# Projection loops written out, the diagonal mask of the maxima moved to VectorE, two spare weight buffers for the gate, values taken in pairs

## The edit

- Projection: the loops over the steps are written out on every engine. Of the weights, 3 pieces are split ahead of the first step, and the others inside it, one or two between its tiles. The second step's input is loaded earlier, the zero padding is stored earlier, and the work on the output weights moves to later tiles in the first step.
- Maxima: the product that adds the diagonal mask is gone. VectorE adds the mask and takes the maximum in one instruction for each head, which writes the masked scores back to PSUM. Banks without the diagonal keep the one reduction.
- Order: a batch of two units of values is awaited (BATCH 2) before TensorE turns to narrow products while wide work is at hand. The costs in the ordering function follow the new masking.
- Finish: two of the gate's seven weight sets have places of their own. One buffer of the combinations is shared with another.

```diff
-BATCH, LEAD, ROW_DELAY = 1, 8000, 4
+BATCH, LEAD, ROW_DELAY = 2, 8000, 4
...
-MAX_FIXED, MAX_COLUMN = 68.0, 1.04
+MAX_FIXED, MAX_COLUMN, MASK_FIXED = 68.0, 1.04, 90.0
...
+def read_time(bank):
+
+    parts = len(bank["heads"]) if bank["mask"] == "diagonal" else 1
+    return parts * (MAX_FIXED + (MASK_FIXED if bank["mask"] == "diagonal" else 0)) + MAX_COLUMN * bank_columns(bank)
...
-        masked = {None: 0, "diagonal": P * len(item["heads"]), "late queries": QH * BLK}[item["mask"]]
+        masked = {None: 0, "diagonal": 0, "late queries": QH * BLK}[item["mask"]]
...
-            dve = max(dve, pe + AFTER_PE) + MAX_FIXED + MAX_COLUMN * bank_columns(m)
+            dve = max(dve, pe + AFTER_PE) + read_time(m)
...
-        def for_all_steps(eng, body):
-            with eng.Fori(0, NCH - 1) as r:
-                body(r, False)
-            body(NCH - 1, True)
+        def for_all_steps(body):
+            for r in range(NCH):
+                body(r, r == NCH - 1)
+
+
+        def pieces_at(r, s, i):
+
+            if step_of(r, s):
+                return ()
+            return (EARLY + i,) if i < TT else (EARLY + TT + 2 * (i - TT), EARLY + TT + 2 * (i - TT) + 1) if i < TT + 3 else ()
+
+        def out_load_at(r, s):
+            return 0 if step_of(r, s) else 3
+
+        def out_parts_at(r, s, f):
+            return [j for j in range(PARTS) if f == (2 + j if step_of(r, s) else (5, 5, 6, 6, 7, 8, 9)[j])]
+
+        def out_sums_at(r, s):
+            return 2 if step_of(r, s) else 4
...
+                if n == STAGES:
+
+                    sp.wait_ge(zeroed, 2)
+                    for part in range(2):
+                        sp.dma_start(q_parts[part, N_KV, :, 0:S], zero16[:, 0:NCH, :].rearrange("p a b -> p (a b)")).then_inc(pad_stored, 16)
+                        sp.dma_start(k_parts[part, N_KV, :, 0:S], zero16[0:HD, 0:NCH, :].rearrange("p a b -> p (a b)")).then_inc(pad_stored, 16)
+                    sp.dma_start(v_parts[N_KV, 0], zero32[:, 0:N_KV // 2, :].rearrange("p a b -> p (a b)")).then_inc(pad_stored, 16)
...
-            with pool.Fori(0, NCH) as r:
+            for r in range(NCH):
...
+            load_x(0, 1)
             for k in range(KC):
                 if k in SPLIT_AT:
                     split_weights(SPLIT_AT.index(k))
                 split_xt(0, 0, k)
-            load_x(0, 1)
-            for n in range(EARLY, len(pieces)):
-                split_weights(n)
-            for i in range(2):
-                act.wait_ge(xt_stored[i], STORED0 + 16 * KC // 2)
             act.wait_ge(small_loaded, 64)
             act.wait_ge(pad_stored, PADS)
-            act.wait_ge(w_lo_done, len(pieces))
...
+                        for n in pieces_at(r, s, i):
+                            split_weights(n)
+                        if f == 0 and step_of(r, s) == 0:
+
+                            for a in range(2):
+                                act.wait_ge(xt_stored[a], STORED0 + 16 * KC // 2)
...
+                        for piece in pieces_at(r, s, n):
+                            split_weights(piece)
...
-                        if s == 0 and not last:
+                        if n == 0:
...
+        mask_wide = sb("mask_wide", [P, PSUM_BANK], BF16)
...
+            nc.vector.memset(mask_wide[:, 0:PSUM_BANK - P], 0.0)
+            nc.vector.tensor_copy(mask_wide[:, PSUM_BANK - P:PSUM_BANK], mask_q[:, :]).then_inc(set_up, 1)
             dve.sem_inc(max_read, MAX0)
-            dve.wait_ge(set_up, 5)
+            dve.wait_ge(set_up, 6)
...
+                if bank["mask"] == "diagonal":
+
+                    dve.sem_inc(diagonals, 1)
+                    for i, h in enumerate(heads):
+                        col = h * TILES + t % TILES
+                        last = nc.vector.tensor_tensor_reduce(src[:, i, :], src[:, i, :], mask_wide[:, PSUM_BANK - w:PSUM_BANK],
+                                                              1.0, LOWEST, ALU.add, ALU.max,
+                                                              accum_out=partial[slot][:, c, bank["seg"], col:col + 1])
+                    last.then_inc(max_read, 1)
+                    return
...
-                if bank["mask"] == "diagonal":
-                    mms.append((whole[:, :, w - P:w], ident_bf[:, :],
-                                mask_q[:, :].unsqueeze(1).to_broadcast([P, len(bank["heads"]), P])))
-                elif bank["mask"] == "late queries":
+                if bank["mask"] == "late queries":
...
-    RAWS, SUMS, INS = 2, 2, 3
+    RAWS, SUMS, INS, SPARES = 2, 2, 3, 2
...
-        w_spare = sb("w_spare", [P, KU, 2, OUTW], F16)
+        w_spare = [sb(f"w_spare{i}", [P, KU, 2, OUTW], F16) for i in range(SPARES)]
...
+        def gate_weights(n):
+
+            return w_spare[n][:, :, :, :] if n < SPARES else w_first[:, PRODUCTS[n - SPARES][1], :, :, :]
...
-                to = w_spare if n == 0 else w_first[:, PRODUCTS[n - 1][1], :, :, :]
-                if n:
-                    sp.wait_ge(multiplied, products(QUADS - 1, n))
-                sp.dma_start(to[:, :, :, :].rearrange("p u a d -> p (u a d)") if n == 0 else
-                             to.rearrange("p u a d -> p (u a d)"), w_parts[1, PRODUCTS[n][1]]).then_inc(w_loaded[n], 16)
+                if n >= SPARES:
+                    sp.wait_ge(multiplied, products(QUADS - 1, n - SPARES + 1))
+                sp.dma_start(gate_weights(n).rearrange("p u a d -> p (u a d)"), w_parts[1, PRODUCTS[n][1]]).then_inc(w_loaded[n], 16)
...
-                    load_weights(0)
+                    for n in range(SPARES):
+                        load_weights(n)
                 if q == QUADS - 1:
-                    for n in range(1, PARTS):
+                    for n in range(SPARES, PARTS):
...
-                    act.wait_ge(combined, 6 * (q - 1) + E_AT)
+                    act.wait_ge(combined, 6 * (q - 1) + F_AT)
...
-                combine(p57, SB7, scale, s5)
+                combine(s5, SB7, scale, s5)
...
-                combine(p157, SB1, scale, p57)
+                combine(p157, SB1, scale, s5)
...
-                    if not gate:
-                        weights_at = w_first[:, PRODUCTS[n][1], :, :, :]
-                    elif n == 0:
-                        weights_at = w_spare
-                    else:
-                        weights_at = w_first[:, PRODUCTS[n - 1][1], :, :, :]
+                    weights_at = gate_weights(n) if gate else w_first[:, PRODUCTS[n][1], :, :, :]
```

More of the change, by code:

```diff
@@ L610, in store_xt @@
             def store_xt(r, s, k):
-                first = isinstance(r, int) and step_of(r, s) == 0
+                first = step_of(r, s) == 0
                 sp.wait_ge(xt_hi_done, step_of(r, s) * KC + k + 1)
@@ L631, in _ @@
                     sp.dma_start(table[:, :, :], rope).then_inc(small_loaded, 16)
[L633 to L637, removed]
             def body(r, last):
@@ L651, in body @@
                     for f in range(NF):
-                        if f == 0:
+                        if f == out_load_at(r, s):
                             sp.wait_ge(w_lo_done, len(pieces))
@@ L657, in body @@
                                 sp.dma_start(stages[:, j, :], w_out_v[s, r + j * KU]).then_inc(out_loaded, 16)
-                        if 2 <= f < 2 + PARTS:
-                            j = f - 2
+                        for j in out_parts_at(r, s, f):
                             at = (s * PARTS + j) % 2
@@ L664, in body @@
                         if f == Z_STORE:
+                            sp.wait_ge(z_copied, step_of(r, s) + 2)
                             sp.dma_start(z_parts[:, tokens(r, s)], z_step[s][:, :]).then_inc(z_stored[s], 16)
@@ L678, in body @@
                                              half[f % 2][a * QH * HALF:(a + 1) * QH * HALF, :]).then_inc(r_stored[f % 2], 16)
-            for_all_steps(sp, body)
+            for_all_steps(body)
             sp.wait_ge(b_steps, B_STEPS)
@@ L711, in _ @@
                         made = SUMS0 + step_of(r, s) * 4
-                        if f == 2:
+                        if f == out_sums_at(r, s):
                             pool.wait_ge(out_loaded, 32 * step_of(r, s) + 32)
@@ L717, in _ @@
                                                     ALU.subtract).then_inc(sums_done, 1)
-                        if f == 3:
+                        if f == out_sums_at(r, s) + 1:
                             pool.wait_ge(sums_done, made + 1)
@@ L721, in _ @@
                                                     ALU.subtract).then_inc(sums_done, 1)
-                        if f == 4:
+                        if f == out_sums_at(r, s) + 2:
                             pool.wait_ge(sums_done, made + 3)
@@ L826, in body @@
                     split_rotated(s, NF - 1)
-            for_all_steps(act, body)
+            for_all_steps(body)
         @block.vector
@@ L839, in take_stats @@
             def take_stats(r, s, t):
-                if isinstance(r, int) and step_of(r, s) == 0:
```

(11 more changed lines are left out.)

## What the kernel has to compute

```python
B, S, D = 2, 2048, 1024          # batch, tokens, width; N_KV 8, Q_PER_KV 4, HEAD_DIM 32
xn = _layernorm(x, axis=-1)

qkv = jnp.einsum('bsh,oh->bso', xn, w_qkv) + b_qkv
...
q = _rope(q, cos, sin)
k = _rope(k, cos, sin)
# query block i (of 64) sees key block j <= i if i - j < 16 or (j + 1) % 8 == 0; elementwise causal inside
scores = jnp.einsum('bqhd,bkhd->bhqk', q, k) * SM_SCALE
scores = jnp.where(mask[None, None], scores, jnp.finfo(scores.dtype).min)
probs = jax.nn.softmax(scores, axis=-1)
ctx = jnp.einsum('bhqk,bkhd->bqhd', probs, v).reshape(B, S, HIDDEN)
s = jnp.einsum('bsh,oh->bso', ctx, w_dense) + b_dense
...
H = jnp.einsum('btd,od->bto', xn, W) + b
z = jnp.einsum('btd,dr->btr', xn, A)
# routing weights over 8 experts from H[:, 1::2, :8] and z @ LiMEs.T: softmax, soft top-2, each for two tokens
p_mix = jnp.einsum('bte,er->btr', weights_full, LiMEs)
g = _silu(H + jnp.einsum('btr,ro->bto', z * p_mix, Bmat) * scaling)
out = x + s * g
```

## Baseline

| | |
|---|---|
| median of 3 runs | 2985.14 us (2983.27 to 2986.22) |
| the profiled execution | 2988.72 us, span 2986.9 us |
| TensorE, VectorE, GpSimd, ScalarE busy over the span | 94%, 72%, 57%, 50% |
| mean granted clock of TensorE | 0.969 |
| diagonal-mask products of the maxima (with those of late queries, from the same line) | 894 records |
| VectorE's combination of a PSUM bank with a second operand, 512 columns (L1894) | 688 ns each |
| TensorE's waits in the first 110 us: for VectorE at the fifth projection tile | 16.2 us, once |
| TensorE idle inside the first gate quad | 3.99 and 1.26 us |
| TensorE idle between projection and attention, for the first group's load | 34.2 us |

### One profiled run, no edit

How to read it: one execution, slowest core, us unless ns; L and a number is a source line. 1 busy time by engine, 2 the same in 40 slices (tenths; PEclk the granted TensorE clock), 3 DMA queues, 4 the chain that set the end, 5 groups by cost and what they waited for, 6 DMA issues and landing times. The chain is left out here.

```text
span 2986.9 us, 64972 instructions
## 1 busy us (share of the span) xinstructions
PE 2809.5 (94%) x20799; PEld 1336.0 (45%) x20799; DVE 2149.3 (72%) x3608; ACT 1505.7 (50%) x3241; POOL 1711.3 (57%) x698
## 2 busy tenths in 40 slices
PE   4999999959999999999999999999999699999998
PEld 2555555524444444444444444444444244444443
DVE  5777788668767767777767677677677577657775
ACT  3333333315666666666666666666666333333332
POOL 0323333326787978878978879788789232222222
PEclk8999999978999999999999999999999799999999
DMA  8434443334202220221122022202210233355564
GB/s 276 142 136 142 139 142 118 116 74 133 46 10 43 42 41 11 46 43 23 31 40 46 10 42 42 43 9 46 43 27 28 99 115 107 108 209 218 216 219 180
DMA packets 142842, 268.78 MB, mean 90 GB/s; under 512 B 17249, under 2 KB 58337, under 8 KB 140578
## 3 DMA queue, kind: packets, MB, share of 16 engines
q1 hardware_dynamic: 119458, 214.10, 26.2%
q10 hardware_dynamic: 23040, 50.34, 4.6%
HBM read 155.06 MB, written 109.05 MB: 88 GB/s over the span
## 5 line engine op out<-in xcount | busy, mean ns | idle before, releaser
L1329 DVE TENSOR_REDUCE partial<-bank 128x1 f32<-128x512 f32 (+4 forms) x1817 | 1102.1, 662 | 392.4 <-PE bank L1424 390.0
L1292 ACT ACTIVATE probs<-bank 128x512 f32<-128x512 f32 (+6 forms) x2368 | 997.5, 488 | 532.7 <-PE bank L1445 496.2
L1249 POOL TENSOR_TENSOR added<-probs 128x2048 f32<-128x2048 f32 (+3 forms) x176 | 606.5, 3450 | 261.7 <-ACT probs L1292 217.1
L1445 PE MATMUL bank<-q_stack,k_stack 97*128 97x512 f16 (+6 forms) x2368 | 705.8, 329 | 28.3 <-issue 21.9
L1424 PE MATMUL bank<-k_stack,q_stack 96*128 96x512 f16 (+4 forms) x2633 | 665.8, 317 | 35.8 <-DMA v_slot<-v_parts 34.2
L1253 POOL TENSOR_TENSOR added<-added,probs 128x2048 f32<-128x2048 f32 (+2 forms) x208 | 664.3, 3194 | 13.2
L2025 PE MATMUL bank<-w_first,mats 128*128 128x512 f16 x2496 | 553.6, 381 | 27.9 <-DVE mats L1879 17.6
L1456 PE MATMUL bank<-probs,v_slot 128*32 128x512 f32 (+6 forms) x4736 | 470.0, 489 | 2.9 <-ACT probs L1292 2.9
L1740 POOL TENSOR_TENSOR result<-tile,shared 128x512 f32<-128x512 f32 x128 | 166.8, 1309 | 476.3 <-DVE tile L1890 238.3
L2025 PEld LDWEIGHTS bank<-w_first,mats 128*128 128x128 f16 x2496 | 243.4, 98 | 330.7 <-issue 41.7
L708 POOL TENSOR_TENSOR rotated<-by_cos,by_sin 128x512 f32<-128x512 f32 x80 | 136.7, 1709 | 436.3 <-DVE by_sin L958 436.3
(11 more groups left out here) (157 smaller groups left out, 3000.2 us busy)
## 6 DMA issues: line engine op xcount, KB each, us to landing
q_stack<-q_parts SPq DMA_DIRECT2D x102, 256.0 KB, 9.4
xin<-x ACTq DMA_DIRECT2D x32, 512.0 KB, 6.8
ctx_parts<-scaled SPq DMA_DIRECT2D x64, 256.0 KB, 2.0
quarters<-ctx_parts SPq DMA_DIRECT2D x32, 512.0 KB, 4.0
dense_parts<-result ACTq DMA_DIRECT2D x64, 256.0 KB, 3.0
quarters<-xt_parts SPq DMA_DIRECT2D x32, 512.0 KB, 6.0
shared<-dense_parts SPq DMA_DIRECT2D x32, 512.0 KB, 5.2
shared<-x SPq DMA_DIRECT2D x32, 512.0 KB, 6.4
```

What stands on the lines that cost most here:

```text
L1249: nc.gpsimd.tensor_tensor(dst, of(members[0]), of(m), ALU.add).then_inc(units_added, 1)
L1292: nc.scalar.activation(probs[PROB_SLOT[unit]][:, h, 0:BLK * n], SCOREB[SCORE_SLOT[k]][:, 0:BLK * n], ACT.Exp, scale=SM_SCALE).then_inc(pro ...
L1329: nc.vector.tensor_reduce(dst, src, AX.X, ALU.max).then_inc(max_read, 1)
L1445: last = nc.tensor.matmul(o, a, b, start=(m == 0), stop=(m == len(mms) - 1), skip_group_check=True)
```

## Timing with the edit

New time over old: 0.9961, so close to no change.

The changed kernel takes 2973.01 us (median of 6 runs, 2971.24 to 2974.82), the kernel before 2985.24 us (6 runs). The ratio is 0.9961, with a 95% interval of 0.9948 to 0.9974: faster by 12 us, where the prediction had 106.

The account below looks back on a forecast made before the run. The prediction took TensorE to bound the kernel where most of the change acts. Savings of 58 + 75 + 14 + 4 = 151 us, less about 45 for waits, left 106 us: 2879 us, with a range of 2830 to 2940.

Parts of the forecast that it names:

- TensorE as the one bound: Steady part of attention: TensorE bounds the kernel, busy 487 of 500 us; GpSimd 417, VectorE 366, ScalarE 329.
- The mask products, 58 us: Maxima in attention: each diagonal bank loses one TensorE product, 0.06 us per 128 columns, about 58 us in all.
- The turns, 75 us: Attention: of 1184 units between wide products, about 450 visits vanish at 0.17 us each, saving 75 us.
- 0.1 us in front of the first narrow product: Attention: the turn to narrow tiles takes 0.1 us from the mask's end to the first value product.
- VectorE, 100 us more: Maxima: 1,024 masked passes replace the diagonal banks' single reductions, adding about 100 us; VectorE goes from 73% to some 85% busy.
- The strongest rival: Masked pass costs some 0.3 us over a reduction; VectorE gains 400 us, limits attention; time near 3060 us; slower: 0.08.
- 45 us of new waits: Shorter attention: GpSimd above 90% and VectorE near 88% busy; their waits take back about 45 us.
- Projection and gate: Projection: interleaved weight splitting gives back about 14 of 16 idle us; gate: 4 of 5 idle us go.
- 1 or 2: Writing the loops out gives 1 or 2 us.

## Review

### Why the prediction was wrong

The prediction said 2879 us, with a range from 2830 to 2940, by a sum of 58 us for the mask products, 75 for turns between wide and narrow products, 14 for the projection and 4 for the gate, less 45 for new waits. The kernel takes 2973.0 us after 2985.2. Projection and finish together gave 22 us where some 18 were forecast; attention, for which 88 us were forecast (58 + 75 - 45), lost 6 us in the trace (1693.7 to 1700.0 us, and 1696.6 in a second trace).

**The main cause of the small gain.** TensorE alternates between stretches of wide products (maxima and scores) and narrow visits (values and sums); a round is two of the 16 groups. Attention's gain was turned into waits for PSUM banks to be read, and the pairs did it, together with the mask on VectorE. With the batch of values put back to one unit, and all else as changed, the kernel took 2936.0 us, 37 us less, and a round 200.7 us instead of 205.4. In the changed kernel TensorE works 7.1 us a round less on wide products than before, and waits 10.7 us a round more in front of them (7.1 to 17.8 us; 7.8 with one unit). The waits in front of products for the maxima are 9.2 us a round, with one unit 1.6; in front of products for the scores 6.8 and 4.4. With VectorE and ScalarE reading only half of the columns, and TensorE's order unchanged, these waits fell to 6.4 us: they are the readers' pace. Each of the two readers (VectorE for the maxima, ScalarE for the scores) has three banks. A stretch of wide products after a narrow visit first fills them; beyond that each bank waits for one to be read. TensorE's timeline in the changed kernel shows it at three maxima banks in a row:

```profile
1206.78 0.38 PE L1455 MATMUL bank<-k_stack,q_stack 96*128 96x512 f16 x1
...
1207.30 0.39 PE L1455 MATMUL bank<-k_stack,q_stack 96*128 96x512 f16 x1
...
1207.64 0.22 PE L1476 MATMUL bank<-mask_k,ident_bf 128*128 128x128 bf16 x1
1207.70 0.27 PE L1476 MATMUL bank<-q_stack,k_stack 97*128 97x256 f16 x1
1207.81 0.22 PE L1476 MATMUL bank<-mask_k,ident_bf 128*128 128x128 bf16 x1
1207.96 0.39 PE L1455 MATMUL bank<-k_stack,q_stack 96*128 96x512 f16 x1
```

The starts of the last two lie 0.66 us apart. The mask product at 1207.81 holds the queue until 1207.87, and the bank starts 0.09 us later. VectorE meanwhile reads without a gap, one masked pass each 0.64 us (in each pair of rows the pass and the reading of its accumulator, whose record lies inside the next pass):

```profile
1207.77 0.73 DVE L1358 CUSTOM_DVE_ANT_0 bank<-bank,mask_wide 128x512 f32<-128x512 f32 x1
1208.41 0.14 DVE L1358 DVE_READ_ACCUMULATOR2_ANT partial<- 128x1 f32 x1
1208.41 0.73 DVE L1358 CUSTOM_DVE_ANT_0 bank<-bank,mask_wide 128x512 f32<-128x512 f32 x1
1209.06 0.14 DVE L1358 DVE_READ_ACCUMULATOR2_ANT partial<- 128x1 f32 x1
```

At 1208.45 TensorE turns to a visit of three units of values and a sum, which lasts to 1211.55:

```profile
1208.45 2.14 PE L1487 MATMUL bank<-probs,v_slot 128*32 128x512 f32 x24
1210.55 1.07 PE L1511 MATMUL bank<-added,ones 128*32 128x512 f32 x8
1211.55 0.41 PE L1455 MATMUL bank<-k_stack,q_stack 96*128 96x64 f16 x8
```

In those 3.1 us nothing refills the banks, and both readers run dry. The next reading of each, with the idle time before it in brackets:

```profile
1212.11 2.48 DVE L1363 TENSOR_REDUCE partial<-bank 128x4 f32<-128x512 f32 x4 [2.26 <-PE bank L1455]
...
1212.44 0.93 ACT L1314 ACTIVATE probs<-bank 128x128 f32<-128x128 f32 x4 [3.50 <-PE bank L1476]
```

By the starts in the trace, pairs left 43 us a round of wide stretches, waits included, that lie more than 2 us behind a visit, where one unit to a batch leaves 7 us, and of the waits above 40 ns 12.8 us a round lay more than 1 us behind a visit, against 2.8.

Long stretches alone are not the cause: with pairs kept and the mask put back on TensorE, 52 us a round lay more than 2 us behind a visit, but the waits more than 1 us behind one were 7.5 us, and the kernel took 2962.1 us, 2 us less than with one unit and the mask on TensorE. There TensorE's wide work is 7.0 us a round longer and VectorE's busy time 7 us shorter (146.5 against 153.3 us), which fits a TensorE that outruns its readers by less. With pairs, taking the mask off TensorE bought no time: a round is 204.5 us with its products and 204.8 with no diagonal mask at all.

The Trainium skill (Perfetto Trace Analysis, Identifying Performance Opportunities, Optimization Strategy) says that a gap which repeats on the engine that should be saturated can mean too few buffers for the next tile; the trace agrees in that the weight loads wait 344 times for VectorE, 0.8 us at most, in 1,200 us. With one unit they wait 213 times, 108 us instead of 127, so the count alone doesn't show the loss; no run had more banks.

**TensorE as the one bound.** The prediction read "busy 487 of 500 us" as TensorE's work and took every us off it as time. That step failed. By the distances of starts, TensorE's wide work was 112.8 us and its narrow streams 65 us (0.86 us for 512 columns of four heads) in a round of 204.5 us; turns and waits were the rest, covered in the busy figure by the matmuls' long way through the array. The Trainium skill (Perfetto Trace Analysis, Identifying the Most-Contended Engine) says that the matmul's busy share is no good measure of how near TensorE is to its limit; the trace agrees: busy went from 487 to 475 of 500 us while the round grew by 0.9 us.

**The mask products, 58 us.** The size was right: wide work fell from 112.8 to 105.7 us a round, 57 us in eight rounds. It isn't all time. With one unit to a batch, moving the mask to VectorE gave 28.5 us (2964.5 to 2936.0 us). The ordering function, for which VectorE's read is dearer and TensorE's bank cheaper, turned to narrow work 66 times a round instead of 52; turns and visits took 2.8 of the 7.1 us back, waits 0.3.

**The turns, 75 us.** The number of units was mis-sized. A float32 product leaves two records, so 4736 records over 4 heads are 592 units and not 1184, and many had already been taken in company: 52 visits a round before, 37 after, 120 fewer in all instead of 450. Turns and visits fell by 2.7 us a round, 22 us in eight rounds, or 0.18 us a visit, where 0.17 was taken: the count failed, not the price. With the mask on TensorE, where the pairs could show their worth alone, they gave 2 us (2964.5 to 2962.1 us): 34 visits instead of 52 saved 4.5 us a round, and waits in wide stretches took 4.3 us back. The 0.1 us in front of the first narrow product was right (5.3 us for 52 visits). The Trainium skill (TensorEngine Tiling (Array Packing), Key Properties) says that a change of tiling mode drains TensorE; the trace agrees in that each turn costs, 0.1 us.

**VectorE, 100 us more.** Mis-sized too, and on the harmless side: busy time rose from 148.0 to 153.3 us a round, 42 us in eight rounds. A masked pass over 512 columns follows the one before it after 0.64 us (median of starts without a gap; 0.62 with one unit to a batch), a plain one after 0.60. With the diagonal mask left out of the maxima under the same order the kernel took 2964.8 us, so the masked pass costs some 8 us. The strongest rival, a masked pass dear enough to bound attention, doesn't occur. The Trainium skill (VectorE: DVE Perf Modes, Two Vector instructions with no wait between them) says that an operation which writes out its accumulator is two instructions; the trace shows both, and their records overlap, so that their sum (0.73 and 0.14 us) isn't the cost of a pass.

**45 us of new waits.** The kind was named, the size not: 10.7 us a round, 86 us in eight rounds. The prediction put them down to high busy shares of GpSimd and VectorE in a shorter attention. But VectorE waits 25% of the time and TensorE waits for it all the same, since VectorE runs dry in narrow visits and can't catch up in wide ones.

**Projection and gate.** The projection gave more than forecast, the gate less. With the two changes of attention undone the kernel takes 2964.5 us, 21 us below the 2985.2 us of before. By the trace 20 of them are the projection's (14 and 1 or 2 were forecast), since TensorE no longer stands for 16 us while weights are split and no longer starts again at half its clock (granted 0.50 before and 1.00 after, at 50 to 60 us). Two gaps of 4.6 and 4.5 us at 207.7 and 354.3 us became one of 3.8 at 111.9, and a new wait of 7.1 us for the rotary table stands at 35.8. The finish gave 2 us (4 forecast): TensorE's idle time from 2655 to 2705 us fell from 10.3 us (4.0, 1.3 and 5.1) to 6.8 (1.9, 3.2, 1.3 and 0.4), all of it put down to VectorE in both profiles; no run tried the spare weight sets alone.

What stays open: why pairs lose 22 of the 37 us even with quick readers (2930.1 against 2908.3 us, VectorE and ScalarE reading half of the columns), so that the readers' pace is not shown to be all of the pairs' cost. TensorE's waits for GpSimd's additions inside visits, 54 us with pairs against 24 us with one unit in 1,190 us, fit it, but no run changed GpSimd's work.

### What to carry to other kernels

Before work is taken off the busiest engine, take apart the distances between its starts: what is work, what are turns, and what are waits for a bank to be read, which a matmul's busy time hides. Where one engine fills a ring of banks for each of two readers, and fills faster than they read, alternate its phases as finely as the ring is deep: three banks covered about 1 us of wide work here, and batching the other phase to save about 0.2 us of turns each time cost more in waits than it saved. Time each half of a change to an ordering function alone: the mask won 28.5 us, the pairs at most 2 us, and both together lost 9 us.

### What the runs showed that was not expected

A masked add-and-maximum over a PSUM bank, written back to PSUM, is almost as quick on VectorE as a plain maximum of it: 0.64 against 0.60 us for 512 columns. TensorE reads 95% busy in a round in which its streams and turns take about 180 of 205 us.
